# Half a Fourier matrix, negated on ScalarE, and small products in another order

## The chip, the cores and the metric

The kernel runs on all 8 cores of one Trainium2 chip. Each core computes one of 8 sequences of 512 tokens and 128 features, and nothing passes between cores. The metric is the device time in microseconds of the slowest core. A core has TensorE (PE in the rows; PEld is its weight load), VectorE (DVE), ScalarE (ACT), GpSimd (POOL), SyncE (SP, which issues most transfers) and 16 DMA engines. PE writes into PSUM, 8 banks of 512 f32 columns, from which DVE and ACT read.

## The reference, cut to what matters

Four residual blocks run one after the other, each wrapped in two layer norms:

```python
x = x + _layernorm(_L0_attn_ref(_layernorm(x), ...))   # attention in the frequency domain
x = x + _layernorm(_L0_ffn_ref(_layernorm(x), ...))    # 8 experts, the best 2, and a shared one
x = x + _layernorm(_L1_attn_ref(_layernorm(x), ...))   # causal attention, 16 heads of 8
x = x + _layernorm(_L1_ffn_ref(_layernorm(x), ...))    # weights mixed by a gate
```

The first block takes the Fourier transform over the 512 tokens and keeps 64 frequencies. A real part and an imaginary part of each give 128 columns of cosines and sines:

```python
q_fft = filt(to_freq(q), freq_q)      # to_freq: einsum('bhsd,fs->bhfd', x, conj(fft_base)); first m = 64 kept
scores = jnp.sum(jnp.real(q_fft * jnp.conj(k_fft)), axis=-1, keepdims=True)
attn = jax.nn.softmax(scores, axis=2)
out = jnp.real(jnp.einsum('bhfd,fs->bhsd', attn * v_fft, fft_base))
```

The last block computes a gate from the tokens' mean and mixes both weight matrices with it:

```python
h = jax.nn.relu(jnp.einsum('bsh,oh->bso', x, gate_w1) + gate_b1)
g = (jnp.einsum('bso,eo->bse', h, gate_w2) + gate_b2).mean(axis=1)
mW1 = W1 + jnp.einsum('be,efh->bfh', g, TW1)
mW2 = W2 + jnp.einsum('be,ehf->bhf', g, TW2)
```

## The kernel before, in words

Each engine has one program written out by hand, and semaphores tie the programs together. An engine works strictly in the order in which its code is written. There is no planner. Tokens lie on the partitions in four tiles of 128 (T = 4); `HALVES` are tiles 0 and 1, and tiles 2 and 3.

**The start.** SP issues the loads in a fixed order: half of x, then `p0` (the Fourier matrix, 512 columns of f32, 256 KB), `p1` (the projection of queries, keys and values, and the filters), `p2` and the rest. ACT issues the other half of x and `bqkv`. While these are on their way, PE runs products of zeros, called idle (`keep_warm`, L540), whose output is never read: their counts are in `WARM_SPECTRUM`, `WARM_NORMS` and the like. DVE normalises x into `xn`, half by half (`z_xn` counts the halves), with ACT giving the reciprocal roots (L381, L382). PE multiplies `xn` by `fwd`, tile by tile, into one bank (L570 to L574): four products of 128 columns. ACT copies the result into `xf` (L398). PE adds the biases of the spectra, three products of one column and one for the padding (L579 to L581), and then multiplies `xf` by the three projections (L584 to L586). DVE forms `kw`, `qk` and `vw`; PE sums over a head's lanes (L591); a softmax over frequencies follows; PE projects (L597) and transforms back (L600).

**The end.** After the second attention PE writes `W1T` into banks 2 and 3 (L841, L842; two products of 256 columns), runs idle products through the layer norms and turns `xn` (`turn`, L555). ACT copies it to `xT`; PE makes the gate's hidden layer for each half (`gate_hidden`, L845), and ACT takes relu and the sum over the tokens (L513; `f_sum`). From the sums PE makes the gates twice: `gate_rows` (L854) makes a column for the mixing of W1, from which DVE makes `picked` (L1166), and `gates_for_all` (L858) makes all gates on all partitions, from which DVE makes `gates` (L1169). `mix` (L870) adds the experts' W1 to banks 2 and 3 on PE in 16 products, each on 32 columns of the array, four beside each other; DVE mixes W2 in 16 steps (L1180), in two halves (`f_w2`). PE multiplies up (`up3`, L880) and down (`down3`, L895). The last eight products down need the second half of W2.

An f32 product takes two passes through PE, so the rows show two instructions for each f32 product in the code.

Of the kernel before, what the change touches and what calls it, by code (L numbers as in the profile page):

```python
# [18 lines left out]
ACT = mybir.ActivationFunctionType  # L19
AX_X = mybir.AxisListType.X  # L20

P = 128
CORES, S, D = 8, 512, 128
T = S // P
EPS = 1e-5
H, HD = 16, 8
M = 64
# [14 lines left out]
F = 512  # L42
# [15 lines left out]
WARM_SPECTRUM = (11, 1, 2, 4, 3)  # L58
# [7 lines left out]
    "p0": dict(fwd=T * P),  # L66
# [44 lines left out]
def build(nc, a, out):  # L111

    with ExitStack() as ctx:
        def sb(name, shape, dt=F32):
            return ctx.enter_context(nc.sbuf_tensor(name, shape, dt))
# [4 lines left out]
        def sems(names):  # L120
            return [sem(n) for n in names.split()]
# [42 lines left out]
        xf, fqk = sb("xf", [P, P]), sb("fqk", [P, M])  # L164
        kw, qk, vw, of = (sb(n, [P, 2, M]) for n in ("kw", "qk", "vw", "of"))
# [46 lines left out]
        z_of, z_proj, z_pb, z_out = sems("z_of z_proj z_pb z_out")  # L212
# [160 lines left out]
        def _(act):  # L373
# [22 lines left out]

            act.wait_ge(z_dft, 1)
            nc.scalar.activation(xf[:], ps[:, 0, 0:P], ACT.Copy).then_inc(z_xf, 1)  # L398
# [137 lines left out]
        def _(pe):  # L536
            def mm(o, lhsT, rhs, start=True, stop=True, **kw):
                return nc.tensor.matmul(o, lhsT, rhs, start=start, stop=stop, **kw)  # L538

            def keep_warm(n, bank=3):  # L540

                for _ in range(n):
                    mm(ps[:, bank, :], idle[:, 0:P], idle[:])
# [25 lines left out]
            pe.wait_ge(loaded["p0"], 16)  # L569
            for t in range(T):  # L570
                if t % 2 == 0:
                    pe.wait_ge(z_xn, t // 2 + 1)
                last = mm(ps[:, 0, 0:P], xn[:, t, :], w["fwd"][:, t * P:(t + 1) * P], start=t == 0, stop=t == T - 1)
            last.then_inc(z_dft, 1)  # L574
            keep_warm(WARM_SPECTRUM[1], 7)
# [5 lines left out]
            mm(ps[:, 2, M:M + 1], padding[:], one[:], stop=False, skip_group_check=True)  # L581
            pe.wait_ge(loaded["p1"], 16)
# [258 lines left out]
            for bank, base in ((2, w["W1T"][:, 0:F // 2]), (3, w["W1T"][:, F // 2:F])):  # L841
                mm(ps[:, bank, 0:F // 2], ident[:], base, stop=False, skip_group_check=True)  # L842
# [8 lines left out]
            pe.wait_ge(brow_loaded, 16)  # L851
            mm(ps[:, 5, 0:1], brow[0:1, T * D:], dc[0:1, 0:1], stop=False, skip_group_check=True)

            def gate_rows(half):  # L854
                pe.wait_ge(f_sum, half + 1)
                return mm(ps[:, 5, 0:1], w["gw2_rows"], hsum[:, half:half + 1], start=False, stop=half == 1, skip_group_check=True)

            def gates_for_all(half):  # L858
                mm(ps[:, 7, 0:E + 1], hsum[:, half:half + 1].to_broadcast([P, P]), w["gw2T"], start=not half, stop=False,
                   skip_group_check=True)  # L860
                return mm(ps[:, 7, E + 1:E + 2], w["gw2_ends"], hsum[:, half:half + 1], start=False, stop=half == 1, skip_group_check=True)

            gate_rows(0)
            gate_rows(1).then_inc(f_g, 1)
            gates_for_all(0)
            gates_for_all(1).then_inc(f_all, 1)
            pe.wait_ge(tw_loaded, 32)
# [337 lines left out]
def _layouts(i):  # L1205
# [3 lines left out]
    w = {}  # L1209
    angle = 2 * np.pi * np.outer(np.arange(S), np.arange(M)) / S  # L1210
    dft = np.concatenate([np.cos(angle), np.sin(angle)], 1)
    w["fwd"] = dft.reshape(T, P, P).transpose(1, 0, 2).astype(f)
    w["inv"] = dft.T.astype(f)
# [4 lines left out]
    for n in "qkv":  # L1218
        w["f" + n] = i["L0_attn_freq_" + n].transpose(0, 2, 1).reshape(P, M)
# [70 lines left out]
```

## Time and profile before

| What | Value |
|---|---|
| median of 3 runs | 117.72 us (116.95 to 117.83) |
| the profiled execution's own time | 117.9 us |
| its span, slowest core (7) | 116.2 us |
| spans of the eight cores | 113.7 to 116.2 us |
| busy: PE, DVE, ACT, POOL | 88%, 63%, 50%, 22% |
| share of the chain of waits: PE, DVE, ACT, DMA | 60%, 19%, 10%, 4% |
| granted clock of PE, mean, core 7 and core 5 | 0.971 and 0.998 |

The span runs from a core's first to its last instruction. The profiled time is 1.7 us longer than the span, and it lies 0.18 us above the median. PE's busy share contains the idle products, so it says nothing of how near PE is to its limit. The granted clock is a share of 2.4 GHz; 0.5 of it is 1.2 GHz. On core 7 the page shows it low in one stretch inside the work, in the slices from 99 to 103 us.

### The profile page before, as it was taken

Reading aid. Unit: us, or ns where it says so; the run is one execution under the profiler, and the core shown is the slowest. Engines: PE = TensorE matmul, PEld = TensorE weight load, DVE = VectorE, ACT = ScalarE, POOL = GpSimd, SP = SyncE. Lnnn points to the kernel's source line nnn. Section 1 sums busy time; section 2 is a strip of 40 time slices with the busy share of each in tenths; the row PEclk is TensorE's granted clock in tenths of the full one; section 3 lists DMA queues with packets and bytes.
Section 4 is the critical chain, followed back from the end, with each engine's and each line's share of the span. In section 5 each row is a group of like instructions: output and inputs, shape, how many; then the busy total and the mean of one; then the engine's idle time right before and its main releaser. Section 6 shows DMA issues by size and latency. Waiting matters only on the chain.

```text
span 116.2 us, 2038 instructions; the slowest of 8 cores (113.7 to 116.2 us)
## 1 busy us (share of the span) xinstructions
PE 101.8 (88%) x724; PEld 55.3 (48%) x724; DVE 73.3 (63%) x241; ACT 58.0 (50%) x110; POOL 25.4 (22%) x68
## 2 busy tenths in 40 slices
PE   5989897979969898996999999989988999999900
PEld 2366544458952552442643453452525356546900
DVE  0623497697988269994896495741317960899180
ACT  3400542666882289200686385577750428245571
POOL 3095002700000710000063135045270025000000
PEclk9999999999999999999999999999999999589995
DMA  2799999997000029367207006100000000000003
GB/s 48 194 308 341 285 345 306 369 344 280 13 0 6 3 99 232 97 152 155 44 1 185 18 1 178 31 0 4 0 0 6 0 0 0 0 0 0 6 0 90
DMA packets 4801, 12.03 MB, mean 104 GB/s; under 512 B 781, under 2 KB 3190, under 8 KB 4535
## 3 DMA queue, kind: packets, MB, share of 16 engines
q1 hardware_dynamic: 4485, 11.76, 34.4%
q10 hardware_dynamic: 306, 0.14, 0.4%
q8 instruction: 6, 0.10, 0.4%
q14 instruction: 4, 0.03, 0.1%
HBM read 10.55 MB, written 1.31 MB: 102 GB/s over the span
## 4 chain that ended last, share of the span: by engine, by line
PE 60%; DVE 19%; ACT 10%; DMA 4%; issue 3%; POOL 1%; SPq 0%; ACTq 0%; DVEq 0%
PE banks L538 55%; DVE mx L1146 8%; DMA p<-in_p 4%; DVE st L916 2%; PE banks L640 2%; DVE prod L968 2%; ACT probs L485 2%; PE banks L804 1%; ACT hid L434 1%; DVE mv L922 1%; ACT wdnT L419 1%; ACT logs L381 1%; PE banks L560 1%; ACT rstd L382 1%; ACT x L532 1%
## 5 line engine op out<-in xcount | busy, mean ns | idle before, releaser
L1146 DVE TENSOR_REDUCE mx<-banks 128x1 f32<-128x512 f32 (+3 forms) x44 | 25.7, 633 | 7.5 <-PE banks L538 7.4
L485 ACT ACTIVATE probs<-banks 128x1024 f32<-128x1024 f32 x20 | 20.1, 1023 | 14.7 <-PE banks L538 14.6
L538 PE MATMUL banks<-idle 128*128 128x512 bf16 x88 | 25.2, 411 | 1.7 <-DVE idle L1036 1.2
L362 POOL TENSOR_SCALAR_AFFINE_SELECT probs<-probs 128x256 f32<-128x256 f32 (+1 forms) x28 | 11.7, 439 | 33.8 <-ACT probs L485 33.6
L538 PE MATMUL banks<-k_in_group,q_in_place 128*128 128x512 bf16 (+3 forms) x64 | 16.4, 302 | 1.0 <-DVE mx L1146 0.6
L538 PE MATMUL banks<-Q,K 73*128 73x384 bf16 (+2 forms) x64 | 14.2, 301 | 1.0 <-issue 1.0
L538 PEld LDWEIGHTS banks<-idle 128*128 128x128 bf16 x88 | 8.6, 104 | 12.1 <-issue 3.2
L538 PE MATMUL banks<-probs,V 128*32 128x512 f32 (+3 forms) x128 | 11.6, 444 | 0.6 <-POOL probs L362 0.6
L538 PE MATMUL banks<-causal,ident 128*128 128x128 bf16 (+1 forms) x52 | 11.6, 230 | 0.0
L538 PE MATMUL banks<-xT,p 128*128 128x256 f32 (+2 forms) x24 | 9.7, 518 | 0.9 <-ACT xT L445 0.8
L538 PEld LDWEIGHTS banks<-Q,K 73*128 73x128 bf16 x64 | 5.2, 97 | 9.7 <-issue 7.9
L320 POOL TENSOR_SCALAR x<-x,shift_of 128x128 f32<-128x128 f32 x12 | 7.2, 618 | 10.1 <-DVE xn L1005 10.1
L538 PEld LDWEIGHTS banks<-k_in_group,q_in_place 128*128 128x128 bf16 x64 | 5.7, 97 | 6.7 <-DVE mx L1146 4.5
L381 ACT ACTIVATE logs<-mv,eps 128x2 f32<-128x2 f32 (+1 forms) x11 | 3.2, 292 | 10.9 <-DVE mv L922 10.8
L1180 DVE SCALAR_TENSOR_TENSOR p<-TW2T,gates,p 128x256 f32<-128x256 f32 x16 | 7.7, 484 | 0.5
L1085 DVE SCALAR_TENSOR_TENSOR u<-banks,gate 128x704 bf16<-128x704 f32 x8 | 6.8, 887 | 0.8 <-PE banks L538 0.5
L434 ACT ACTIVATE hid<-banks 128x640 bf16<-128x640 bf16 (+1 forms) x8 | 5.9, 755 | 2.5 <-PE banks L640 2.5
L538 PEld LDWEIGHTS banks<-xT,p 128*128 128x128 f32 (+1 forms) x24 | 4.1, 194 | 5.2 <-issue 2.0
L1156 DVE COPY p<-banks 128x512 f32<-128x512 f32 (+1 forms) x4 | 2.1, 553 | 6.3 <-PE banks L538 6.3
L538 PEld LDWEIGHTS banks<-causal,ident 128*128 128x128 bf16 x52 | 5.1, 98 | 1.6
L313 POOL TENSOR_TENSOR dev<-vx,rstd 128x4 f32<-128x4 f32 x3 | 0.6, 198 | 24.0 <-ACT rstd L382 24.0
L916 DVE BATCH_NORM_STATS2 st<-banks 128x6 f32<-128x128 f32 x12 | 3.0, 284 | 3.8 <-PE banks L538 3.8
(140 smaller groups left out, 145.9 us busy)
## 6 DMA issues: line engine op xcount, KB each, us to landing
TW1T<-in_TW1T SPq DMA_DIRECT2D x1, 2048.0 KB, 18.4
TW2T<-in_TW2T SPq DMA_DIRECT2D x1, 2048.0 KB, 23.6
p<-in_p SPq DMA_DIRECT2D x2, 704.0 KB, 9.7
Q<-q_parts SPq DMA_DIRECT2D x12, 96.0 KB
K<-k_parts SPq DMA_DIRECT2D x12, 96.0 KB
p<-in_p SPq DMA_DIRECT2D x1, 828.0 KB, 12.9
k_parts<-qkp SPq DMA_DIRECT2D x2, 256.0 KB, 3.6
p<-in_p SPq DMA_DIRECT2D x1, 448.0 KB, 6.7
```

What stands on the lines that cost most here:

```text
L320: last = nc.gpsimd.tensor_scalar(x[:, t, :], x[:, t, :], shift_of[:, t:t + 1], None, ALU.subtract)
L362: last = nc.gpsimd.affine_select(out=diagonals, in_=diagonals, pattern=[[0, diagonals.shape[1]], [1, P]], base=0, channel_multiplier=-1, c ...
L381: step.link(nc.scalar.activation(logs[:, tiles], source, ACT.Ln, bias=bias))
L434: nc.scalar.activation(hid[:, t % 2, first:end, :], ps[:, 4 + half, :].bitcast(BF16)[:, 0:(end - first) * P].rearrange("p (c s) -> p c s", ...
L485: nc.scalar.activation(probs[:, g % 2, 2 * j:2 * j + 2, :], ps[:, bank:bank + 2, :], ACT.Exp, scale=SCALE)\
L538: return nc.tensor.matmul(o, lhsT, rhs, start=start, stop=stop, **kw)
L640: last = nc.tensor.transpose(ps[:, 4 + half, :].bitcast(BF16)[:, (c - first) * P:(c - first + 1) * P], u[:, t % 2, c * P:(c + 1) * P], ide ...
L916: return step.mark(nc.vector.bn_stats(out=st[:, t, :], in_=rows(t)))
L968: return step.mark(nc.vector.scalar_tensor_tensor(out=prod[:, t % 2, :], in0=rows(t), scalar=2.0 / D, in1=xn[:, t, :], op0=ALU.mult, op1=A ...
L1085: nc.vector.scalar_tensor_tensor(out=o, in0=ps[:, 2 * half:2 * half + 2, 0:PAIR].rearrange("p k (e n) -> p k e n", e=2), scalar=0.0, in1=g ...
L1146: nc.vector.tensor_reduce(out=mx[:, first:first + heads, t], in_=scores, op=ALU.max, axis=AX_X)\
L1180: ins = nc.vector.scalar_tensor_tensor(out=mW2[:, cols], in0=TW2T[:, e, cols], scalar=gates[:, e:e + 1], in1=sum_so_far, op0=ALU.mult, op1 ...
```

## The change

`fwd` holds only the rows of tokens 0 to 255, in 256 columns (128 KB). The frequencies are ordered with the even ones first, in the matrix, in its inverse `inv` and in the filters. A token 256 places later has the same cosine and sine at an even frequency, and the negated ones at an odd frequency. So tiles 2 and 3 use the same columns for the even frequencies and a negated copy, `minus_odd`, for the odd ones. ACT makes this copy, and PE multiplies by it with 64 columns. That makes six products where four were. ACT's copy to `xf` puts real and imaginary parts back in place. The biases of the spectra and of the padding come ahead of the transform. The count of idle products ahead of it is 8 and was 11, and the new count behind the biases is 0.

In the last block, the product with `brow` moves ahead of the norms, `gates_for_all(0)` moves ahead of `gate_rows(1)`, and the second product with `W1T` moves behind all gates.

```diff
-WARM_SPECTRUM = (11, 1, 2, 4, 3)
+WARM_SPECTRUM = (8, 1, 2, 4, 3, 0)
-    "p0": dict(fwd=T * P),
+    "p0": dict(fwd=S // 2),
+        minus_odd = sb("minus_odd", [P, T // 2, M])
@@ ScalarE
+            act.wait_ge(loaded["p0"], 16)
+            nc.scalar.activation(minus_odd[:], w["fwd"].rearrange("p (t q f) -> p t q f", t=T // 2, q=2)[:, :, 1, :], ACT.Copy, scale=-1.0)\
+                .then_inc(z_odd, 1)
             act.wait_ge(z_dft, 1)
-            nc.scalar.activation(xf[:], ps[:, 0, 0:P], ACT.Copy).then_inc(z_xf, 1)
+            nc.scalar.activation(xf[:].rearrange("p (r q f) -> p q r f", r=2, q=2),
+                                 ps[:, 0, 0:P].rearrange("p (q r f) -> p q r f", q=2, r=2), ACT.Copy).then_inc(z_xf, 1)
@@ TensorE, the start
             keep_warm(WARM_SPECTRUM[0], 7)
-            pe.wait_ge(loaded["p0"], 16)
-            for t in range(T):
-                if t % 2 == 0:
-                    pe.wait_ge(z_xn, t // 2 + 1)
-                last = mm(ps[:, 0, 0:P], xn[:, t, :], w["fwd"][:, t * P:(t + 1) * P], start=t == 0, stop=t == T - 1)
-            last.then_inc(z_dft, 1)
-            keep_warm(WARM_SPECTRUM[1], 7)
             pe.wait_ge(bqkv_loaded, 16)
             pe.wait_ge(dc_made, 1)
             pe.wait_ge(padding_made, 2)
             for i in (1, 0, 2):
                 mm(ps[:, SPECTRA_IN[i], 0:1], bqkv[0:1, i * D:(i + 1) * D], dc[0:1, 0:1], stop=False, skip_group_check=True)
             mm(ps[:, 2, M:M + 1], padding[:], one[:], stop=False, skip_group_check=True)
+            keep_warm(WARM_SPECTRUM[5], 7)
+            pe.wait_ge(loaded["p0"], 16)
+            pe.wait_ge(z_xn, 1)
+            for t in range(T // 2):
+                mm(ps[:, 0, 0:P], xn[:, t, :], w["fwd"][:, t * P:(t + 1) * P], start=t == 0, stop=False, skip_group_check=True)
+            pe.wait_ge(z_odd, 1)
+            pe.wait_ge(z_xn, 2)
+            for t in range(T // 2):
+                mm(ps[:, 0, 0:M], xn[:, T // 2 + t, :], w["fwd"][:, t * P:t * P + M], start=False, stop=False, skip_group_check=True)
+                last = mm(ps[:, 0, M:2 * M], xn[:, T // 2 + t, :], minus_odd[:, t, :], start=False, stop=t == T // 2 - 1,
+                          skip_group_check=True)
+            last.then_inc(z_dft, 1)
+            keep_warm(WARM_SPECTRUM[1], 7)
@@ TensorE, the last block
             pe.wait_ge(loaded["p7"], 16)
-            for bank, base in ((2, w["W1T"][:, 0:F // 2]), (3, w["W1T"][:, F // 2:F])):
-                mm(ps[:, bank, 0:F // 2], ident[:], base, stop=False, skip_group_check=True)
+            def first_weight(half):
+                mm(ps[:, 2 + half, 0:F // 2], ident[:], w["W1T"][:, half * F // 2:(half + 1) * F // 2], stop=False, skip_group_check=True)
+
+            first_weight(0)
+            pe.wait_ge(brow_loaded, 16)
+            mm(ps[:, 5, 0:1], brow[0:1, T * D:], dc[0:1, 0:1], stop=False, skip_group_check=True)
             warm_through_norms(2, 1)
...
             gate_hidden(1)
-            pe.wait_ge(brow_loaded, 16)
-            mm(ps[:, 5, 0:1], brow[0:1, T * D:], dc[0:1, 0:1], stop=False, skip_group_check=True)
...
             gate_rows(0)
+            gates_for_all(0)
             gate_rows(1).then_inc(f_g, 1)
-            gates_for_all(0)
             gates_for_all(1).then_inc(f_all, 1)
+            first_weight(1)
             pe.wait_ge(tw_loaded, 32)
             pe.wait_ge(f_picked, 1)
@@ _layouts
+    frequency = np.concatenate([np.arange(0, M, 2), np.arange(1, M, 2)])
+    angle = 2 * np.pi * np.outer(np.arange(S), frequency) / S
+    dft = np.stack([np.cos(angle), np.sin(angle)], 1)
+    w["fwd"] = dft[:S // 2].reshape(T // 2, P, 2, 2, M // 2).transpose(1, 0, 3, 2, 4).astype(f)
+    w["inv"] = dft.reshape(S, P).T.astype(f)
```

PE at the start of the program, before (`p0` is the Fourier matrix, `p,xn` or `p0,xn` a product of the transform; a semaphore in brackets is waited for ahead of the row):

```order
L538 MATMUL banks<-idle 128x512 [waits idle_made]
L538 MATMUL banks<-idle 128x512 x10
L538 MATMUL banks<-p0,xn 128x128 [waits z_xn,p0_loaded]
L538 MATMUL banks<-p0,xn 128x128
L538 MATMUL banks<-p0,xn 128x128 [waits z_xn]
L538 MATMUL banks<-p0,xn 128x128
L538 MATMUL banks<-idle 128x512
L538 MATMUL banks<-dc,bqkv 128x1 [waits padding_made,dc_made,bqkv_loaded]
```

and in the change:

```order
L543 MATMUL banks<-idle 128x512 [waits idle_made]
L543 MATMUL banks<-idle 128x512 x7
L543 MATMUL banks<-dc,bqkv 128x1 [waits padding_made,dc_made,bqkv_loaded]
L543 MATMUL banks<-dc,bqkv 128x1 x2
L543 MATMUL banks<-one,padding 128x1
L543 MATMUL banks<-p0,xn 128x128 [waits z_xn,p0_loaded]
L543 MATMUL banks<-p0,xn 128x128
L543 MATMUL banks<-p0,xn 128x64 [waits z_xn,z_odd]
L543 MATMUL banks<-minus_odd,xn 128x64
L543 MATMUL banks<-p0,xn 128x64
L543 MATMUL banks<-minus_odd,xn 128x64
L543 MATMUL banks<-idle 128x512
```

The four small products moved from behind the transform to ahead of it, in the place of three idle ones.

PE between the gate's hidden layer and the mixing of W1, before (`brow` holds the gates' bias, `hsum,p7` with one column is `gate_rows` or the second product of `gates_for_all`, `p7,hsum` with nine is its first):

```order
L538 MATMUL banks<-xT,p7 128x256 [waits f_xT]
L538 MATMUL banks<-dc,brow 128x1 [waits brow_loaded]
L538 MATMUL banks<-hsum,p7 128x1 [waits f_sum] x2
L538 MATMUL banks<-p7,hsum 128x9
L538 MATMUL banks<-hsum,p7 128x1
L538 MATMUL banks<-p7,hsum 128x9
L538 MATMUL banks<-hsum,p7 128x1
L538 MATMUL banks<-TW1T,picked 32x256 [waits f_picked,tw_loaded]
```

and in the change:

```order
L543 MATMUL banks<-xT,p7 128x256 [waits f_xT]
L543 MATMUL banks<-hsum,p7 128x1 [waits f_sum]
L543 MATMUL banks<-p7,hsum 128x9
L543 MATMUL banks<-hsum,p7 128x1
L543 MATMUL banks<-hsum,p7 128x1 [waits f_sum]
L543 MATMUL banks<-p7,hsum 128x9
L543 MATMUL banks<-hsum,p7 128x1
L543 MATMUL banks<-p7,ident 128x256
L543 MATMUL banks<-TW1T,picked 32x256 [waits f_picked,tw_loaded]
```

The gates of the first half moved ahead of the wait for the second half's sum, and a product of 256 columns now stands between the gates and the mixing.

## Rows read from the trace of the kernel before

**Rows 1.** The spans of the cores and their mean granted TensorE clock.

```profile
core 2: 116.2 us, clock 0.974
...
core 4: 115.0 us, clock 0.972
core 5: 115.4 us, clock 0.998
...
core 7: 116.2 us, clock 0.971
```

**Rows 2.** Timeline, core 7, start: start us, length us, what [idle before <-releaser].

```profile
1.24 4.88 PE L538 MATMUL banks<-idle 128*128 128x512 bf16 x11 [1.24 <-DVE idle L1036]
...
4.63 0.15 PEld L538 LDWEIGHTS banks<-idle 128*128 128x128 bf16 x1 [0.27 <-issue]
...
5.06 0.15 PEld L538 LDWEIGHTS banks<-idle 128*128 128x128 bf16 x1 [0.28 <-issue]
...
5.24 1.11 DVE L931 TENSOR_SCALAR xn<-x,mv,rstd 128x128 f32<-128x128 f32 x4 [0.20 <-ACT rstd L382]
...
6.50 1.25 PEld L538 LDWEIGHTS banks<-p,xn 128*128 128x128 f32 x8 [1.29 <-DMA p<-in_p]
...
7.97 0.28 ACT L398 ACTIVATE xf<-banks 128x128 f32<-128x128 f32 x1 [2.35 <-PE banks L538]
8.08 0.74 PEld L538 LDWEIGHTS banks<-dc,bqkv 1*128 1x128 f32 x6 [0.32 <-issue]
...
9.06 0.74 PEld L538 LDWEIGHTS banks<-xf,p 128*128 128x128 f32 x6
...
10.39 0.52 PEld L538 LDWEIGHTS banks<-qk,p 128*128 128x128 f32 x4 [0.46 <-issue]
```

**Rows 3.** Timeline, core 1, start, weight loads alone.

```profile
4.19 0.53 PEld L538 LDWEIGHTS banks<-idle 128*128 128x128 bf16 x3 [0.26 <-issue]
5.94 0.97 PEld L538 LDWEIGHTS banks<-p,xn 128*128 128x128 f32 x8 [1.22 <-issue]
...
8.22 0.74 PEld L538 LDWEIGHTS banks<-xf,p 128*128 128x128 f32 x6
```

**Rows 4.** DMA issues of core 7: size and time to landing.

```profile
p<-in_p SPq DMA_DIRECT2D x1, 256.0 KB, 5.2
```

**Rows 5.** Stretches, core 7: us, PE busy (instructions), PEclk, DMA share, GB/s.

```profile
6.50:7.94 1.44, 1.44 (x9) 1.00 1.00 324
...
99.50:102.00 2.50, 2.50 (x28) 0.50 0.00 0
```

**Rows 6.** Timeline, core 7, from the gates to the products down.

```profile
97.00 0.29 PEld L538 LDWEIGHTS banks<-dc,brow 1*128 1x128 f32 x2 [0.33 <-issue]
...
97.48 0.19 ACT L513 ACTIVATION_READ_ACCUMULATOR probs<-banks,p 128x1 f32 x1
...
97.94 0.30 PEld L538 LDWEIGHTS banks<-p,hsum 128*128 128x128 f32 x2
...
98.39 0.30 PEld L538 LDWEIGHTS banks<-p,hsum 128*128 128x128 f32 x2
...
98.93 3.37 PE L538 MATMUL banks<-TW1T,picked 128*32 128x256 f32 x32
99.04 0.17 DVE L1169 SCALAR_TENSOR_TENSOR gates<-banks,p 128x10 f32<-128x10 f32 x1 [0.56 <-PE banks L538]
...
99.58 8.16 DVE L1180 SCALAR_TENSOR_TENSOR p<-TW2T,gates,p 128x256 f32<-128x256 f32 x16
...
106.87 3.73 PE L538 MATMUL banks<-p,probs 128*128 128x128 f32 x32
```

**Rows 7.** Timeline, core 5, the same place: mixing of W1, products down.

```profile
98.93 1.93 PE L538 MATMUL banks<-TW1T,picked 128*32 128x256 f32 x32
...
105.22 1.95 PE L538 MATMUL banks<-p,probs 128*128 128x128 f32 x16
...
107.80 2.05 PE L538 MATMUL banks<-p,probs 128*128 128x128 f32 x16 [0.63 <-DVE p L1180]
```

More of the change, by code:

```diff
@@ L211, in build @@
             "z_xn z_dft z_xf z_qkv z_qk z_score z_max z_exp")
-        z_of, z_proj, z_pb, z_out = sems("z_of z_proj z_pb z_out")
+        z_of, z_proj, z_pb, z_out, z_odd = sems("z_of z_proj z_pb z_out z_odd")
         e_cast, e_xn, e_tr, e_xT, e_xTb, e_logit, e_exp = sems("e_cast e_xn e_tr e_xT e_xTb e_logit e_exp")
@@ L1209, in _layouts @@
     w = {}
[L1210 to L1213, printed above, removed]
+    frequency = np.concatenate([np.arange(0, M, 2), np.arange(1, M, 2)])
[3 more added lines that the diff above has]
+    w["inv"] = dft.reshape(S, P).T.astype(f)
     w["wqkvT"] = i["L0_attn_w_qkv"].T
@@ L1218, in _layouts @@
     for n in "qkv":
-        w["f" + n] = i["L0_attn_freq_" + n].transpose(0, 2, 1).reshape(P, M)
+        w["f" + n] = i["L0_attn_freq_" + n].transpose(0, 2, 1).reshape(P, M)[:, frequency]
     def on_all(row):
```

## The prediction, made before the changed kernel had run

> **What bounds the kernel now.** I read the cores' spans first, then the timelines of both places that the change touches, on the slowest core and on others, and then the granted clock by stretches. The spans [rows 1] show two kinds of core: 2, 4 and 7 ran at a mean granted clock of 0.971 to 0.974, core 5 at 0.998. The two slowest, 2 and 7, took 116.2 us, core 5 took 115.4.
>
> At the start a chain crosses all engines. On core 7 PE's transform begins at 6.50, released by the landing of the Fourier matrix; `xf` is copied at 7.97 and ready at 8.25; but PE then works through the biases from 8.08, and the projections start only at 9.06 [rows 2]. So 0.8 us of the chain is PE being busy with small products that nobody waits for yet. DVE had made the first half of `xn` about 5.85 (half of the 1.11 us from 5.24, and some pipelining), so 0.6 us is the matrix's late landing. On core 1 the transform begins at 5.94 and the projections at 8.22 [rows 3].
>
> At the end core 7 and core 5 start the mixing of W1 at the same 98.93. Core 7 takes 3.37 us for it [rows 6] and core 5 takes 1.93 [rows 7]. Core 7 ran it at a granted clock of 0.50, which is 1.2 GHz [rows 5]. On core 5 another thing then bounds: its last 16 passes down start at 107.80, released by DVE's mixing of W2 and 0.63 us idle before that [rows 7]. On core 7 the products down run without a break from 106.87 [rows 6]. So the fall of the clock costs core 7 only 116.2 - 115.4 = 0.8 us, because DVE's chain stands right behind.
>
> **The end, part by part.** (a) Gates. In the old order the first half's gates (97.94) and the second half's (98.39) both follow the second sum, which ACT delivers at 97.48 + 0.19 = 97.67 [rows 6]. With `brow` gone from 97.00, `gate_rows(0)` and the first gates fit between 96.98 and 97.65, and nothing is late. The second gates then take the first ones' place: 98.39 - 97.94 = 0.45 us earlier. DVE's `gates` (99.04) and its 16 steps from 99.58 move by as much. They end near 107.30. PE's earlier 16 passes down end at 105.22 + 1.95 = 107.17 on a core like 5 [rows 7], so the full 0.45 counts there. ACT and DVE have nothing else in front of these steps.
>
> (b) `W1T`'s second half. Two passes of 256 columns, 0.21 us each, stand behind the gates: 98.39 to 98.82 or so. The mixing waits for `picked`, which is ready at 98.48 as before. It starts near 98.87, against 98.93: nothing gained, nothing lost. The place where it was, ahead of the norms, and where `brow` now is, lies under idle products: 0.
>
> (c) The clock. On core 7 it falls right behind the stretch from 97.0 to 98.93, in which PE has products of 1 and 9 columns alone; on core 5, with the same work at the same times, it does not [rows 6, 7]. With the same cause the outcome goes both ways, so little should be needed to tip it. The change shortens the stretch from 1.93 to some 1.4 us and puts 0.43 us of 256-column products behind it. I expect that no core falls there any more. A core like 7 then ends like core 5, -0.8, and with (a) -1.25 in all; a core like 5 gains 0.45.
>
> **The start, part by part.** (d) The load. 128 KB less at the 324 GB/s of this stretch [rows 5] is 0.40 us off a landing of 5.2 us [rows 4]. Core 7's transform starts at 6.10; on cores that wait for `xn` nothing moves. (e) The transform. Eight passes of 128 columns become four of 128 and eight of 64. At the full clock loads follow at (0.97 - 0.19)/7 = 0.11 us for 128 columns [rows 3], and at (0.52 - 0.19)/3 = 0.11 for 64 [rows 2]: a pass of 64 costs as much, so +4 x 0.11 = +0.44. The Trainium skill, "TensorE: Matmul & The Clock Gate", section "Back-to-back issue gap", has 1 to 64 columns at about 60 cycles against 134 for 128; by that the split would add nothing. The trace's 0.11 for both speaks against it here. (f) ScalarE's negation. Like the copy to `xf`, 0.28 us, behind the landing: ready at 6.05 + 0.3 = 6.35, when the second half of `xn` is ready (5.24 + 1.11). Hidden; were it twice as long, it would cost 0.25. (g) The biases leave the path: the projections follow `xf` at 8.25 + 0.05 instead of 9.06, -0.76. They need eight passes, 0.9 us, between the last idle product and the transform. `bqkv` is issued ahead of that and I take its landing as early enough; if it lands only with the old Fourier matrix, at 6.45, the cost is up to 0.9 + 0.35.
>
> (h) The idle products. On core 7 they follow each other at 5.06 - 4.63 = 0.43 us for 512 columns [rows 2], the 1.2 GHz level, though the row of the granted clock reads 1.00; on core 1 at about 0.2 from 4.19 [rows 3], the 2.4 GHz level. So the rise comes at about 4.2 on some cores and after 5.06 on others. Core 7's transform still has part of it: 1.25 us for the loads against 0.97. Eight at the slow pace end at 1.24 + 8 x 0.427 = 4.65. Behind them PE has one-column products and then nothing until about 5.9, where before it had full products until 6.12. So the rise, which comes in dense work, is lost on the late cores, and I expect it there only within or after the projections. The price: +0.11 for each of four passes of the transform (core 7 had 0.28 of this already), six of the projections, and +0.21 for each of two idle products behind them, before PE reaches the sum over lanes. That is 0.43 + 0.64 + 0.43 = 1.5 us, of which about 0.3 hides in the wait for `qk` (PE idle 0.46 ahead of 10.39 [rows 2]) and 0.1 in the wait for `xn`: near 1.1.
>
> Sums for the start: a core with an early rise, like 1: +0.44 - 0.76 = -0.3. A core with a late one: +0.44 - 0.76 + 1.1 = +0.8 if cold throughout, and +0.2 if the rise comes amid the projections; I take +0.4. Core 7, with its 0.40 and 0.28: near 0.
>
> **The sum.** The slowest core will be one that starts slowly and mixes at 98.93: core 5's 115.4 - 0.45 + 0.4 = 115.35, against 116.2: -0.8. The profiled 117.9 becomes 117.1. The median shown is 0.18 lower, so 117.72 - 0.8 = **116.9**.
>
> **Rivals.** *A. Forecast* (45%): the clock's fall at the end goes, the late rise at the start leaves a loss of 0.2 to 0.6 there: 116.7 to 117.2. The Trainium skill, "TensorE: Matmul & The Clock Gate", section "Why this matters for your kernels", advises to keep TensorE busy without a break until its clock is released, which speaks against three idle products fewer; core 7's 0.43 us per product agrees that the clock starts low, and no row here shows what a break does to its rise.
>
> *B. The rise is not lost* (30%): the one-column products and the short wait leave it where it is. For it: core 7's rise came while the transform's first passes ran, right behind a gap. Then every core gains 0.3 at the start: 115.4 - 0.45 - 0.3 = 114.65, -1.5: 116.2. Against it: core 7 shows 1.2 GHz still after 3.8 us without a break (1.24 to 5.06), more than all that the change leaves.
>
> *C. The clock rises early and falls again* (13%): on cores like 1 the gap ahead of the transform, a stretch of one-column products like that of the end, makes it fall at about 7.6. Cold projections, idle products and softmax wait cost +0.9 on a core that mixed as late as 5: 115.4 - 0.45 + 0.9 = 115.85, -0.3: 117.4.
>
> *D. Slower* (12%): the fall at the end stays on some core, since its stretch is only a quarter shorter, and then DVE's earlier chain is worth nothing, as PE bounds (core 7). With a late rise, +0.4 to +0.8, the slowest is 116.2 + 0.4 to 0.8: 118.1 to 118.5. It decides if the clock still reads 0.5 in the mixing on a core that also started cold. That `gates` comes no earlier (the order doesn't do what it says) is in here too: +0.45 on A, 117.4.
>
> **How the numbers follow.** About 1%, 1.2 us, is what a measurement of this kernel can tell from no change. Faster than 116.54 is B and the lower end of A: 0.37. Slower than 118.9 is only the end of D: 0.05. Same 0.58. The range, 115.9 to 118.0, holds A, B and C and their spread by a few tenths, and leaves out most of D and the far ends.
>
> **What would show it.** Late rise: on some cores the idle products, and the projections behind them, at the slow spacing (six loads in more than 1.2 us, not 0.74). End: mixing in 1.93 us on all cores and `gates` 0.45 us earlier against the start of the gates' sums; PE's last 16 passes released by DVE everywhere. If projections take 0.74 everywhere and start 0.3 to 0.8 us earlier, B holds. A wait of PE for `bqkv`, or a transform that starts later than 6.3, would make the start worse than forecast.

## The result, and the profile after

The changed kernel took **119.63 us** (median of 4 runs, 119.37 to 120.19). The kernel before, timed beside it, took 117.44 us. The ratio is 1.021, with a 95% interval of 1.014 to 1.027: slower, by 1.7 to 3.2 us. Whether it is slower by more than 2% stays open. The comparisons leave out runs in which part of the chip was disturbed. The profiled execution took 119.82 us with a span of 118.1, against 117.9 and 116.2 before.

The spans of the cores come first, as in [rows 1].

```profile
core 0: 118.1 us, clock 0.993
core 1: 114.3 us, clock 0.984
core 2: 114.7 us, clock 0.984
...
core 7: 116.4 us, clock 0.995
```

The slowest core has one of the highest mean clocks, 0.993. So its loss is not in a stretch that this column counts. In the timeline of core 0's start (start us, length us, what, and in brackets the idle time before it and what ended it) the loss can be read:

```profile
1.24 3.60 PE L543 MATMUL banks<-idle 128*128 128x512 bf16 x8 [1.24 <-DVE idle L1050]
...
4.77 1.35 PEld L543 LDWEIGHTS banks<-dc,bqkv 1*128 1x128 f32 x6 [0.83 <-issue]
...
5.10 1.11 DVE L945 TENSOR_SCALAR xn<-x,mv,rstd 128x128 f32<-128x128 f32 x4 [0.20 <-ACT rstd L383]
5.39 0.29 ACT L399 ACTIVATE minus_odd<-p 128x128 f32<-128x128 f32 x1
6.00 0.54 PEld L543 LDWEIGHTS banks<-one,padding 1*128 1x128 f32 x2
...
6.56 1.36 PEld L543 LDWEIGHTS banks<-p,xn 128*128 128x128 f32 x6
7.80 0.55 PEld L543 LDWEIGHTS banks<-minus_odd,xn 128*128 128x128 f32 x2
...
8.65 0.55 PEld L543 LDWEIGHTS banks<-minus_odd,xn 128*128 128x128 f32 x2
...
9.42 0.28 ACT L402 ACTIVATE xf<-banks 128x128 f32<-128x128 f32 x1 [3.74 <-PE banks L543]
9.81 1.35 PEld L543 LDWEIGHTS banks<-xf,p 128*128 128x128 f32 x6 [0.59 <-issue]
...
11.69 1.19 PEld L543 LDWEIGHTS banks<-qk,p 128*128 128x128 f32 x4 [0.28 <-issue]
...
13.71 0.15 PEld L543 LDWEIGHTS banks<-idle 128*128 128x128 bf16 x1 [0.28 <-issue]
14.09 0.53 PEld L543 LDWEIGHTS banks<-idle 128*128 128x128 bf16 x3 [0.23 <-issue]
14.74 0.41 PEld L543 LDWEIGHTS banks<-p,of 128*128 128x128 f32 x2
```

Every group of weight loads is slow, whatever its product is. Six loads of the biases take 1.35 us, where they took 0.74 before [rows 2]; so do six of the projections. Idle products still stand 0.43 us apart at 13.71, the 1.2 GHz level, and go to the fast spacing only between 13.71 and 14.09. The last row is the projection of `of`, which ends this chain. It starts at 14.74. In the trace before, core 0 had the same four points of the chain (the transform, `xf`, the sum over lanes, the projection of `of`) here:

```profile
6.17 1.07 PEld L538 LDWEIGHTS banks<-p,xn 128*128 128x128 f32 x8 [0.96 <-issue]
...
7.47 0.28 ACT L398 ACTIVATE xf<-banks 128x128 f32<-128x128 f32 x1 [1.63 <-PE banks L538]
...
9.89 0.52 PEld L538 LDWEIGHTS banks<-qk,p 128*128 128x128 f32 x4 [0.46 <-issue]
...
11.89 0.30 PEld L538 LDWEIGHTS banks<-p,of 128*128 128x128 f32 x2 [0.26 <-DVE of L1052]
```

Core 5 of before, on which the forecast was built, had the projection of `of` at 11.87, and core 7 at 12.39.

The same step comes at 12.91 on core 1 and at 11.67 on core 2. Four rows compare core 1 and core 2. First come the projections, from the timeline of each, core 1 ahead of core 2; then a stretch of each in the same order (us, busy time and instructions of PE, PEld, DVE, ACT, POOL, PEclk, DMA share, GB/s):

```profile
8.31 1.36 PEld L543 LDWEIGHTS banks<-xf,p 128*128 128x128 f32 x6 [0.55 <-issue]
```

```profile
8.21 0.74 PEld L543 LDWEIGHTS banks<-xf,p 128*128 128x128 f32 x6 [0.55 <-issue]
```

```profile
8.50:11.50 3.00, 3.00 (x13) 2.57 (x14) 0.87 (x3) 0.00 (x0) 2.35 (x3) 0.50 1.00 328
```

```profile
8.50:11.50 3.00, 2.91 (x18) 1.58 (x18) 1.40 (x6) 0.41 (x2) 2.13 (x3) 1.00 0.97 334
```

On core 1 the clock had risen in time, and then the granted clock fell to 0.50 with the projections. On core 2 it stayed. So three courses stand side by side in one execution. On cores 0, 6 and 7 the rise comes at 12.8 to 14.0, and the `of` projection at 14.3 to 14.7. On cores 1, 3, 4 and 5 an early rise is followed by a fall at 7.7 to 8.4, and the projection comes at 12.6 to 12.9. Only core 2 keeps an early rise through this chain; its clock fell later, at about 36 us, and was back before 40.

The end of the program, core 0's timeline, answers to [rows 6, 7]:

```profile
101.35 0.26 DVE L1180 TENSOR_SCALAR picked<-p,banks 128x64 f32<-128x64 f32 x1 [3.14 <-PE banks L543]
...
101.72 0.17 DVE L1183 SCALAR_TENSOR_TENSOR gates<-banks,p 128x10 f32<-128x10 f32 x1
...
102.16 1.93 PE L543 MATMUL banks<-TW1T,picked 128*32 128x256 f32 x32
102.27 8.16 DVE L1194 SCALAR_TENSOR_TENSOR p<-TW2T,gates,p 128x256 f32<-128x256 f32 x16
...
110.48 1.86 PEld L543 LDWEIGHTS banks<-p,probs 128*128 128x128 f32 x16 [0.28 <-DVE p L1194]
```

`gates` follows `picked` by 101.72 - 101.35 = 0.37 us; before it was 0.82 (98.22 to 99.04 on core 7). The mixing takes 1.93 us and PE's last 16 passes are released by DVE, both on all eight cores. The end is as forecast.

**The account**, in positions on the time axis, core 0 of after against core 5 of before, where `picked` is made here:

```profile
98.22 0.26 DVE L1166 TENSOR_SCALAR picked<-p,banks 128x64 f32<-128x64 f32 x1 [3.14 <-PE banks L538]
```

The `of` projection is 14.74 - 11.87 = 2.87 later. From there to `picked` it loses 0.26 more. From `picked` to the end of the span it takes 16.75 instead of 17.19, so it gains 0.44. Together +2.69: 118.10 against 115.41. Core 7, which bounded before, had lost 0.77 us more at its end, so the span grew by 1.92. I had forecast -0.8. The end is right, the start is wrong. This is the account of one execution. In the other three the slowest cores took 117.6 to 118.5 us, and two of them show a mean clock of 0.953 and 0.955. That points to a fall of the clock in the work there, but no trace of those executions was kept.

### The profile page after: what moved, and what is told of

It reads as the page before. It is cut to its first block, busy times and chain, and to the rows that moved or that the text cites. A ratio compares the mean times of both kernels' runs of the same rounds, so it can differ in the third digit from the quotient of the medians.

```text
span 118.1 us, 2042 instructions; the slowest of 8 cores (114.3 to 118.1 us)
## 1 busy us (share of the span) xinstructions
PE 103.3 (87%) x725; PEld 57.8 (49%) x725; DVE 73.1 (62%) x241; ACT 58.0 (49%) x111; POOL 25.6 (22%) x68
## 2 busy tenths in 40 slices
DMA packets 4801, 11.89 MB, mean 101 GB/s; under 512 B 781, under 2 KB 3318, under 8 KB 4535
## 4 chain that ended last, share of the span: by engine, by line
PE 56%; DVE 26%; ACT 10%; issue 4%; POOL 1%; ACTq 0%; DVEq 0%
PE banks L543 52%; DVE mx L1160 8%; DVE p L1194 7%; DVE st L930 2%; PE banks L651 2%; DVE prod L982 2%; ACT probs L490 2%; PE banks L815 1%; ACT hid L439 1%; DVE mv L936 1%; ACT wdnT L424 1%; ACT logs L382 1%; PE banks L565 1%; ACT rstd L383 1%; ACT x L537 1%
## 5 line engine op out<-in xcount | busy, mean ns | idle before, releaser
L543 PEld LDWEIGHTS banks<-probs,V 128*32 128x32 f32 x128 | 2.6, 108 | 4.8 <-issue 2.4
```

## The experiments

**Gates alone.** The kernel before with only the new places of `first_weight`, `brow` and the gates' products.

```diff
...
             gate_rows(0)
+            gates_for_all(0)
             gate_rows(1).then_inc(f_g, 1)
-            gates_for_all(0)
             gates_for_all(1).then_inc(f_all, 1)
+            first_weight(1)
```

> The kernel before with the last block's new order alone. Theory 1 (the whole loss is at the start, the end gained what was forecast): no core shows a fall of the clock between the gates and the products down, gates comes 0.38 us behind picked instead of 0.82, and the time is 0.8 to 1.2 us below before, 116.3 to 116.6. Theory 2 (the new order costs something in itself, for example the late product with W1T): same as before or slower, 117.4 or more.

Measured: 117.33 us (median of 10 runs), ratio 0.996 (0.9916 to 0.9998). The end of core 0, from its timeline:

```profile
97.51 0.26 DVE L1169 TENSOR_SCALAR picked<-p,banks 128x64 f32<-128x64 f32 x1 [3.14 <-PE banks L538]
...
97.88 0.17 DVE L1172 SCALAR_TENSOR_TENSOR gates<-banks,p 128x10 f32<-128x10 f32 x1
```

Again 0.37 between the two. The 0.45 us fit the ratio (0.43% is 0.5 us). I had expected 0.8 to 1.2 us. The 0.8 us from the clock's fall are not all to be seen in the median, though the interval reaches to 1.0 us. Another loss may stand in part of their place. This is a stretch of core 5 (us, busy time and instructions of PE alone, then PEclk, DMA share, GB/s):

```profile
36.00:38.00 2.00, 1.95 (x7) 0.50 0.00 0
```

The clock fell at about 35 us on cores 4 and 5 and was back before 40. In the profiled execution of before no core had that; core 2 of the changed kernel had it. As this place is the same in all these programs, which cores are caught there seems to differ between executions. What it costs was not measured by itself.

**The start alone.** The changed kernel with the end as before: the gates' products, `brow` and `W1T`'s second half at their old places.

```diff
...
             gate_rows(0)
+            gate_rows(1).then_inc(f_g, 1)
             gates_for_all(0)
-            gate_rows(1).then_inc(f_g, 1)
             gates_for_all(1).then_inc(f_all, 1)
-            first_weight(1)
```

> The change without the last block's new order. Theory 1: the start's loss stands alone, the projection behind the softmax starts at 12.6 to 14.7 us as in the changed kernel, the clock falls at the end again on some cores, and the time is 0.5 to 1.2 us above the changed kernel, 120.1 to 120.8. Theory 2: below the changed kernel.

Measured: 120.03 us (4 runs), ratio 1.014 (1.002 to 1.027). The loss is in this part. The kernel was not 0.5 to 1.2 us above the changed one, as I had expected: its ratio is even a little below 1.021, and the intervals overlap. So the gain of the end does not show in this comparison of times. On core 2, the slowest, the `of` projection is late and the fall at the end is there as well, by the row of its stretch (all engines, columns as for cores 1 and 2 above):

```profile
101.50:104.50 3.00, 3.00 (x29) 1.21 (x21) 2.79 (x8) 0.42 (x2) 0.00 (x0) 0.50 0.00 0
```

The fall at the end can be counted over all profiled executions, since every core shows whether its 32 passes of the mixing took 1.93 us or 2.8 to 3.5. With the old order (before, this one, and eight idle products alone, below) it was long on 7 of 24 cores: 4, 1 and 2. With the new order (seven kernels, after among them) it was long on none of 56. The last two kernels of this section, also in the new order, are not counted; one core of theirs had 3.3 us. The new order does two things at once, a shorter stretch of small products and one of 256 columns behind it, and no run separates them.

**Twelve idle products.** The changed kernel with more of them ahead.

```diff
-WARM_SPECTRUM = (8, 1, 2, 4, 3, 0)
+WARM_SPECTRUM = (12, 1, 2, 4, 3, 0)
```

> The changed kernel with 12 idle products ahead of the biases instead of 8. Theory 1 (the rise of the clock was lost because dense work stopped at 4.65 us): the clock has risen on every core by about 7.2 us, every load of the biases and of the transform then follows at 0.11 us, the transform starts near 7.3 and the projection behind the softmax near 12.8 on every core; time near 117.2, 2.4 us below the changed kernel. Rival (the wait for the biases and the longer transform cost this by themselves, whatever the clock): the 1.7 us of idle products are added, 121.

Measured: 118.13 us (10 runs), ratio 1.003 (0.999 to 1.007). The four products take the loss from 2.1% to 0.3%. By the idle spacing and the loads, the rise came by about 7.1 on all eight cores, as expected. Core 0's start, from its timeline:

```profile
6.47 1.05 PEld L543 LDWEIGHTS banks<-dc,bqkv 1*128 1x128 f32 x6 [0.84 <-issue]
...
7.75 0.74 PEld L543 LDWEIGHTS banks<-p,xn 128*128 128x128 f32 x6
...
9.74 0.74 PEld L543 LDWEIGHTS banks<-xf,p 128*128 128x128 f32 x6 [0.55 <-issue]
...
11.07 0.52 PEld L543 LDWEIGHTS banks<-qk,p 128*128 128x128 f32 x4 [0.46 <-issue]
...
13.07 0.30 PEld L543 LDWEIGHTS banks<-p,of 128*128 128x128 f32 x2 [0.26 <-DVE of L1066]
```

From the end of the biases on all loads are fast. From the transform to the sum over lanes it takes 11.07 - 7.75 = 3.32 us, where before took 3.62 on core 5 (6.25 to 9.87). That is -0.30, and the prediction's (e) and (g) together say +0.44 - 0.76 = -0.32. But the transform starts at 7.75 now (6.4 to 7.75 over the cores), 1.5 us later than there, since the biases stand between it and the idle products. The time came out some 0.9 us above the expected 117.2, and against the gates alone (0.996, above) 0.7% are left. This later start is the likely reason. The products that bring the clock up and the biases both want the time ahead of `xn`, and there is not enough of it for both.

**Eight idle products, nothing else.** The kernel before with three fewer.

```diff
-WARM_SPECTRUM = (11, 1, 2, 4, 3)
+WARM_SPECTRUM = (8, 1, 2, 4, 3)
```

> The kernel before with 8 idle products instead of 11, and nothing else. Theory 1 in its simplest form (three idle products fewer suffice to lose the rise): on about half of the cores the transform and the projections run at the low clock, projection behind the softmax 1 to 2 us later there, time 118.5 to 119.5. Rival (it takes the biases ahead of the transform as well): no core is later than before, 117.4.

Measured: 122.65 us (4 runs), ratio 1.038 (1.026 to 1.051). One number of the tuple, three idle products, costs 3.8%, where the whole change cost 2.1%. I had expected 118.5 to 119.5 us and half of the cores. Core 0's timeline:

```profile
5.54 1.78 PEld L538 LDWEIGHTS banks<-p,xn 128*128 128x128 f32 x8 [1.61 <-DMA p<-in_p]
...
9.77 1.36 PEld L538 LDWEIGHTS banks<-xf,p 128*128 128x128 f32 x6
...
14.37 0.30 PEld L538 LDWEIGHTS banks<-p,of 128*128 128x128 f32 x2 [0.23 <-DVE of L1052]
```

The transform starts even earlier than before, at 5.54, and the `of` projection comes at 14.37 all the same. Seven cores have the rise only at 13.1 to 17.2 and the `of` projection at 14.4 to 16.6. Core 7 had the rise at about 4.2 and the projection at 11.72. It ends at 113.7 us, the others at 117.1 to 120.1.

**Half matrix, biases behind.** The changed kernel with eleven idle products and the biases where they were.

```diff
-WARM_SPECTRUM = (8, 1, 2, 4, 3, 0)
+WARM_SPECTRUM = (11, 1, 2, 4, 3, 0)
...
             keep_warm(WARM_SPECTRUM[0], 7)
-            for i in (1, 0, 2):
-                mm(ps[:, SPECTRA_IN[i], 0:1], bqkv[0:1, i * D:(i + 1) * D], dc[0:1, 0:1], stop=False, skip_group_check=True)
-            mm(ps[:, 2, M:M + 1], padding[:], one[:], stop=False, skip_group_check=True)
...
             keep_warm(WARM_SPECTRUM[1], 7)
+            for i in (1, 0, 2):
+                mm(ps[:, SPECTRA_IN[i], 0:1], bqkv[0:1, i * D:(i + 1) * D], dc[0:1, 0:1], stop=False, skip_group_check=True)
+            mm(ps[:, 2, M:M + 1], padding[:], one[:], stop=False, skip_group_check=True)
```

> The changed kernel with 11 idle products and the biases behind the transform, as before; the half matrix, its negated copy and the last block's new order stay. Theory 1 (the loss is the low clock; the half matrix costs its four added passes): every load at 0.11 us once the clock has risen, which it does by 7.2 us on all cores; projections up to 0.44 us later than in the kernel of the new order alone, time 117.3 to 117.8. Rival (the half matrix is itself the loss): above 118.5.

Measured: 118.03 us (10 runs), ratio 1.001 (0.997 to 1.006). Core 0's timeline:

```profile
6.32 0.81 PEld L543 LDWEIGHTS banks<-p,xn 128*128 128x128 f32 x6 [1.11 <-issue]
6.35 0.92 PE L543 MATMUL banks<-p,xn 128*128 128x128 f32 x6 [0.23 <-DVE xn L945]
...
7.98 0.28 ACT L402 ACTIVATE xf<-banks 128x128 f32<-128x128 f32 x1 [1.79 <-PE banks L543]
8.09 0.74 PEld L543 LDWEIGHTS banks<-dc,bqkv 1*128 1x128 f32 x6 [0.26 <-issue]
```

Start of the transform to `xf` is 7.98 - 6.32 = 1.66 us, against 1.20 before on core 5: +0.46 for four passes, forecast +0.44. Compared with the gates alone this kernel is about 0.5% behind (1.001 against 0.996; the intervals overlap). Half the matrix brings nothing back for its four passes, because the transform on this core waits for `xn` and not for the load. The time lies a little above the expected 117.3 to 117.8 and below the rival's 118.5, and the interval ends at 1.006 where that of the changed kernel begins at 1.014. So the half matrix is not the large loss.

**Full matrix, biases ahead.** The kernel before with the new gates, eight idle products and the biases ahead.

```diff
-WARM_SPECTRUM = (11, 1, 2, 4, 3)
+WARM_SPECTRUM = (8, 1, 2, 4, 3)
...
             keep_warm(WARM_SPECTRUM[0], 7)
+            for i in (1, 0, 2):
+                mm(ps[:, SPECTRA_IN[i], 0:1], bqkv[0:1, i * D:(i + 1) * D], dc[0:1, 0:1], stop=False, skip_group_check=True)
+            mm(ps[:, 2, M:M + 1], padding[:], one[:], stop=False, skip_group_check=True)
             pe.wait_ge(loaded["p0"], 16)
...
```

> The whole matrix, 8 idle products, the biases ahead of the transform, and the last block's new order. Theory 1: the clock is late here too; on cold cores the biases still end near 6.5 us, the transform takes 8 loads of 0.21 instead of 12, so the projections start near 9.0 instead of 9.8, and the time is 0.5 to 1 us below the changed kernel, 118.6 to 119.2. Rival (the half matrix is itself the loss): 117.2 or less.

Measured: 119.10 us (4 runs), ratio 1.013 (1.007 to 1.019). Core 0's timeline:

```profile
6.56 1.78 PEld L538 LDWEIGHTS banks<-p,xn 128*128 128x128 f32 x8
9.06 1.22 PEld L538 LDWEIGHTS banks<-xf,p 128*128 128x128 f32 x6 [0.70 <-issue]
```

The clock is late or falls on seven cores. Eight slow passes to the projections instead of twelve: these start at 9.06, not 9.81 as in after, 0.75 earlier. The difference in the ratios fits this (0.8% of 117.7 is 0.9 us), though the intervals overlap. Against the experiment with eight idle products alone, 1.038, this kernel has half of the loss or less; it has the new gates as well, which gave 0.4%. Two things can have done it. The biases' eight slow passes no longer stand between the transform and the projections (7.98 to 9.77 there). And PE had the biases where it stood idle for 1.61 us ahead of the transform there: here four cores had the clock up for the transform, there one. How much each is worth was not separated. In neither case do the biases replace the three idle products.

**Biases between the projections.** The kernel before with the new gates and eleven idle products; behind the transform only the bias of the first projection, the other two each just ahead of its own projection.

```diff
-            for i in (1, 0, 2):
+            def spectral_bias(i):
                 mm(ps[:, SPECTRA_IN[i], 0:1], bqkv[0:1, i * D:(i + 1) * D], dc[0:1, 0:1], stop=False, skip_group_check=True)
+            spectral_bias(1)
             mm(ps[:, 2, M:M + 1], padding[:], one[:], stop=False, skip_group_check=True)
...
             for i in (1, 0, 2):
+                if i != 1:
+                    spectral_bias(i)
```

> The whole matrix, 11 idle products and the last block's new order; behind the transform only the bias of the first projection and the padding, the other two biases each just ahead of its own projection. Theory 1: the clock rises as before, the first projection starts 0.05 us behind xf (about 1.58 us behind the start of the transform instead of 2.28), the second one 0.22 us later than without a bias between, and the projection behind the softmax comes 0.45 to 0.6 us earlier than before. Time 0.5 us below the kernel of the new order alone, 0.8 to 1.1 us below before: 116.6 to 116.9. Rival (the slowest core is set by other places, so the start's gain is not seen in the maximum): as the new order alone, 117.3.

Measured: 117.63 us (12 runs), ratio 0.997 (0.993 to 1.000). No loss of the clock, but no gain over the gates alone. Core 1's timeline says why:

```profile
6.43 0.97 PEld L538 LDWEIGHTS banks<-p,xn 128*128 128x128 f32 x8 [1.50 <-DMA p<-in_p]
...
8.27 0.30 PEld L538 LDWEIGHTS banks<-xf,p 128*128 128x128 f32 x2
8.68 0.29 PEld L538 LDWEIGHTS banks<-dc,bqkv 1*128 1x128 f32 x2
8.99 0.30 PEld L538 LDWEIGHTS banks<-xf,p 128*128 128x128 f32 x2
9.41 0.29 PEld L538 LDWEIGHTS banks<-dc,bqkv 1*128 1x128 f32 x2
9.72 0.30 PEld L538 LDWEIGHTS banks<-xf,p 128*128 128x128 f32 x2
...
10.26 0.63 PEld L538 LDWEIGHTS banks<-qk,p 128*128 128x128 f32 x4
```

The projections start 1.84 us behind the transform (6.43 to 8.27) instead of 2.28 before. Then a pair with 1 row behind a pair with 128 rows starts 0.41 us after it (8.27 to 8.68), and one with 128 rows behind one with 1 row 0.31 us (8.68 to 8.99), where pairs of the same kind follow at about 0.22. The sum over lanes comes 3.83 us behind the transform, against 3.62 before. The passes are the same in number, but a change to one row costs about 0.2 here and a change back about 0.1. Why was not tested.

**The same, with three idle products in the middle.** Three idle products were put ahead of the last `down` of the expert block, against the fall at 35 us.

```diff
+            keep_warm(3)
             down(T - 1)
```

> The kernel of e7_interleaved with three idle products more, ahead of the last products down of the expert block, where TensorE waits 0.87 us for ScalarE. Theory: the fall of the clock at 35 to 36 us, which some cores of several kernels show, comes behind transposes and this wait, and goes with it; slowest core 0.2 to 0.4 us lower than e7_interleaved. Rival: the fall stays or costs nothing, same time as e7_interleaved.

Measured: 117.04 us (12 runs), ratio **0.9945** (0.990 to 0.999): 0.65 us below the kernel before, and the only kernel besides the gates alone whose interval lies below 1, by little. No core of its profiled execution has the fall at 35. But no core of the kernel without the three products has it in its profiled execution either, so that they prevent it is not shown, and the two intervals overlap.

**The gates with the three idle products,** without the interleaving, and **two biases ahead of the first projection.** The second adds to the first: the passes of two biases stand behind the transform, those of the padding and of the third bias ahead of the third projection, and one of the two idle products behind the projections is gone.

```diff
+            keep_warm(3)
             down(T - 1)
```

> The last block's new order (as e1_gates_only) and the three idle products ahead of the last products down of the expert block (as e8_interleaved_mid), with the start as before. Theory (the interleaved biases of e7 and e8 cost 0.2 us, the new order and the idle products gain): 0.1 to 0.3 us below e1_gates_only and e8_interleaved_mid, 116.8 to 117.0, ratio to before 0.992 to 0.995; no core's clock falls between 30 and 45 us. Rival (the fall at 35 us costs nothing that shows in the slowest core): as e1_gates_only, 0.996.

```diff
...
+            spectral_bias(1)
+            spectral_bias(0)
...
+                if i == 2:
+                    mm(ps[:, 2, M:M + 1], padding[:], one[:], stop=False, skip_group_check=True)
+                    spectral_bias(2)
```

> As e9_gates_mid, and the biases of the first two projections alone behind the transform; the padding and the third bias stand behind the second projection, ahead of the third; one idle product behind the projections instead of two. Theory (a product of one row behind one of 128 rows starts 0.41 us later instead of 0.22, and the two switches of e7 ahead of the second projection were its loss; here one stands, behind it): the sum over lanes starts 0.2 to 0.35 us earlier against the start of the transform than before (3.62 us on core 5), time 0.2 to 0.3 us below e9. Rival (any switch delays the lanes): as e9 or later.

Measured: ratios 0.9955 (0.985 to 1.006) and 0.9945 (0.988 to 1.001). Which of the three variants is best, and whether the three idle products by themselves bring the 0.2%, stays open. The first one's profiled execution holds a warning. Its core 7 had all eleven idle products, and a longer wait than others for the transform. Its timeline:

```profile
7.43 1.78 PEld L538 LDWEIGHTS banks<-p,xn 128*128 128x128 f32 x8 [2.22 <-issue]
...
17.23 0.41 PEld L538 LDWEIGHTS banks<-p,of 128*128 128x128 f32 x2 [0.25 <-issue]
```

Slow loads again, and the `of` projection at 17.23; the other seven have it at 11.9 to 12.6, and with 118.9 us core 7 is the slowest by 3.8. So eleven idle products don't make the early rise sure. This is one core in one execution, and what set it apart was not tested.

## Why the prediction was wrong, step by step

(a) Gates, -0.45: right. `gates` follows `picked` by 0.37 instead of 0.82, in the changed kernel and with the gates alone.

(b) `W1T`'s second half, 0: right. The mixing starts 102.16 - 101.35 = 0.81 behind `picked`; before it was 98.93 - 98.22 = 0.71 on core 7. A tenth is lost, but on PE, and DVE's chain bounds.

(c) The clock at the end, -0.8: the fall went as forecast, 7 of 24 cores against 0 of 56. The reason that I gave for it was not tested by itself, and what it is worth in the median I could not separate from (a): the two together came to 0.4% alone, or 0.5 us (0 to 1.0), where I had expected 0.8 to 1.2.

(d) The load, -0.40 on cores that wait for it: no gain. On core 0 the matrix had landed by 5.39, when ScalarE could negate it. The first half of `xn`, for which the transform waits, is ready some 0.72 us behind the start of its row (5.60 to 6.32 with the biases behind), here at about 5.82, and PE is busy with biases until 6.00 + 0.54 = 6.54.

(e) Four added passes, +0.44 at the full clock: right, +0.46 where the clock is up. At the low clock it failed with (h). A 64-column pass costs as much as a 128-column one at both levels: about 0.11 and about 0.21. The Trainium skill, "TensorE: Matmul & The Clock Gate", section "Back-to-back issue gap", has about 60 cycles for up to 64 columns and 134 for 128; the trace shows no such difference.

(f) The negation: right. It ran 5.39 to 5.68 and its first reader came at 7.80.

(g) The biases off the path, -0.76: right at the full clock (with (e) -0.30 measured with twelve idle products). But I let them have their place ahead of the transform for nothing, "0.9 us" for eight passes. At the low clock they take 6.56 - 4.77 = 1.79, and put the transform off to 6.56; in the trace before core 0 had it at 6.17, and by its `xn` it could now have started near 5.82.

**(h) The idle products: this is the step that failed.** The mechanism was right, a late rise on the cores where it comes late, and so was rival C for others. The size was off. I took +0.4 for the start of the slowest core, and +0.8 as the worst, "if cold throughout". Core 0 was cold throughout and, against core 0 of before, lost 14.74 - 11.89 = 2.85. Four terms make this up:

- the transform starts 0.39 later (6.56 against 6.17), under the biases; I had 0;
- from there to `xf`, +1.56 (2.86 against 1.30). Twelve slow passes replace eight fast ones. My (e) and the +0.11 on four passes, less 0.1 of waiting for `xn`, gave 0.77;
- `xf` to the sum over lanes, -0.15 (-0.70 and +0.55). Mine: -0.76 + 0.64 + 0.43 - 0.3 of waiting for `qk` = 0.0;
- the sum over lanes to the `of` projection, +1.05. It has four f32 passes and seven idle products, most of them slow as well, and I had left them out, because I let the rise come by then at the latest.

Two assumptions stand behind these terms. I priced the eight passes of the biases, and most of the transform's, at the full clock though they stood ahead of the rise; every f32 pass there took 0.20 to 0.22 us, whatever its columns. And the rise came not "amid the projections" but about 4.2 us after their start (9.81 to some 14.0 on core 0). The forecast span was 115.35 and the measured one 118.1; 2.87 - 0.4 = 2.47 of this difference are the start, and most of the rest, 0.26, is lost between the projection of `of` and `picked`. That stretch took 84.7 to 86.8 us on the eight cores of this execution, and 86.6 on core 0; why it differs was not followed up.

**The rivals.** C (13%), an early rise and a fall "at about 7.6", happened on four cores of eight, at 7.7 to 8.4. I had its price at +0.9; core 1 with its 12.91 lost 1.0 against 11.87. In this execution it was not the slowest core that did this. B (30%), the rise not lost, is core 2 alone, with its 11.67. D (12%), the slower one, gave 118.1 to 118.5, the nearest and still 1.1 short of the 119.6; its reason, the fall at the end, was on no core. I should have given "slower" far more than 0.05. The row for a large loss was in the prediction: core 7 at the low clock still after 3.8 us of full products, "more than all that the change leaves". I held it only against B, and didn't ask what is left to bring the clock up once those products are gone. The Trainium skill's advice in "Why this matters for your kernels" of the same page, to keep TensorE busy until its clock is released, agrees with the experiment in which three idle products fewer cost 3.8%; core 7 of the gates with the three idle products shows that eleven of them did not always do.

## What to carry to other kernels

Idle products ahead of a chain are part of it: before taking some away for other small work, price the whole chain behind them at the low clock, every pass and every idle product up to the next dense stretch, and take this as the bad end of the range. Moving small products out of a chain pays only if the place where they go has room; here the clock's rise and `xn` had already filled it. Read each core by itself: one execution held three courses of the clock, and the slowest core sets the time.

## What was not expected of the hardware

- At the low clock an f32 pass takes about 0.21 us whatever its width: (8.65 - 7.80)/4 = 0.21 with 64 columns, (6.00 - 4.77)/6 = 0.21 with one, (7.80 - 6.56)/6 = 0.21 with 128 and 64 mixed.
- Three idle products of 0.43 us fewer moved the rise from about 7 us at the latest (profiled execution of before) to between 13.1 and 17.2 on seven of eight cores: 1.3 us of work less, 6 to 10 us of low clock more.
- The row of the granted clock doesn't show this. Core 0 of after ran at the low level until about 14.0 and has a mean of 0.993, higher than core 1, which was 3.8 us faster. Only the spacing of instructions tells it at the start.
- A product of 1 row behind one of 128 rows starts 0.41 us after it, and the other way round 0.31 us, against some 0.22 between equals.
